# Moving a stage's opening into the stage before it, and writing out its loop, in a six-stage network on one core

### What does this kernel compute?

```python
def _L2_ffn_ref(x, norm_w, wq, keys, expert_down, expert_up):
    HEADS, DIM_KEY, K, NUM_KEYS = 8, 32, 16, 64
    inv = jax.lax.rsqrt(jnp.mean(x * x, axis=-1, keepdims=True) + EPS)
    x_norm = x * inv * norm_w
    q = (x_norm @ wq).reshape(B, T, HEADS, 2, DIM_KEY)
    sim = jnp.einsum('bthpd,hkpd->pbthk', q, keys)
    s1, i1 = jax.lax.top_k(sim[0], K)
    s2, i2 = jax.lax.top_k(sim[1], K)
    all_idx = (i1[..., :, None] * NUM_KEYS + i2[..., None, :]).reshape(B, T, HEADS, K * K)
    all_scores = (s1[..., :, None] + s2[..., None, :]).reshape(B, T, HEADS, K * K)
    final_scores, pk = jax.lax.top_k(all_scores, K)
    final_idx = jnp.take_along_axis(all_idx, pk, axis=-1)
    wd = expert_down[final_idx]
    wu = expert_up[final_idx]
    hidden = jnp.einsum('btd,bthkd->bthk', x_norm, wd)
    hidden = jax.nn.gelu(hidden, approximate=False)
    hidden = hidden * jax.nn.relu(final_scores)
    return jnp.einsum('bthk,bthkd->btd', hidden, wu)
...
t = t + _L2_attn_ref(_ln_t(t), ...)
t = t + _L2_ffn_ref(_ln_t(t), ...)
```

### What does the change do?

A new class, PeerFront, holds buffers and semaphores that live through both stages. The attention, given one, loads the query weights and the keys early, turns the keys, normalizes images 0 to 3 a second time (now with their attention added) in its iterations 11 to 14, makes the queries and scores of the first 256 tokens in iterations 12 and 13, and runs 13 slices of two groups each of the search in iterations 13 to 16. The expert stage's opening then normalizes six tiles, not eight, searches the six groups that are left, turns the table of expert_down between the normalization's steps, and takes the candidates' searches of the two tiles apart. Chunks 2 to 9 are written out one after the other.

```diff
--- before.py
+++ after.py
+class PeerFront:
+
+    NH, NK, DK, TOP = 8, 64, 32, 16
+    G16 = 2 * NH
+    TT, NTILE = 128, 2
+    CT = NTILE * TT
+    IMAGES = 4
+    PAIR = 2
+    QUERIES_AT = ((12, 10), (13, 0))
+    SCORES_AT = ((13, 2), (13, 4), (13, 6), (13, 8))
+    QUERIES_OUT_AT = ((12, 11), (13, 1))
+    SCORES_OUT_AT = ((13, 3), (13, 5), (13, 7), (13, 9))
+    SEARCH_AT = ((13, 5), (13, 7), (13, 9), (13, 11), (14, 3), (14, 5), (14, 9), (14, 11), (14, 11), (15, 5), (15, 9), (15, 11), (16, 5))
...
+    def slices(self):
+
+        PER = self.G16 // self.PAIR
+        return [(j // PER, self.PAIR * (j % PER)) for j in range(len(self.SEARCH_AT))]
...
+    AHEAD = front.IMAGES if front is not None else 0
...
+                if B <= n + LEAD_N < B + AHEAD:
+                    j = n + LEAD_N - B
+                    sp.wait_ge(normed, n + LEAD_N + 1)
+                    sp.dma_start(image(front.xn_dram.rearrange("k p t -> p k t"), j), xn[j % 2][:, :, :]).then_inc(front.stored, 16)
...
+            def turn_keys():
+                pe.wait_ge(front.w_in, 16 * 3)
+                for m in range(4):
+                    mm = nc.tensor.transpose(o_ps[:, m * front.NK:(m + 1) * front.NK], front.keys_n[:, m * P:(m + 1) * P],
+                                             ident[0:front.NK, 0:front.NK])
+                mm.then_inc(front.keys_turned, 1)
+
+            def front_queries(b):
+
+                if b == 0:
+                    pe.wait_ge(normed, B + 2)
+                    pe.wait_ge(v_ready, B)
+                else:
+                    pe.wait_ge(front.half_out, 1)
+                for m in (2 * b, 2 * b + 1):
+                    for j, (t0, cols) in enumerate(((0, HW), (HW, front.CT - HW))):
+                        o0 = (m - 2 * b) * front.CT + t0
+                        for k in range(KC):
+                            mm = nc.tensor.matmul(io_ps[0][:, o0:o0 + cols], front.wq[:, k, m * P:(m + 1) * P], xn[j][:, k, 0:cols],
+                                                  start=(k == 0), stop=(k == KC - 1))
+                mm.then_inc(front.half_done if b == 0 else front.q_done, 1)
+
+            def front_scores(t, b):
+
+                if b == 1:
+                    pe.wait_ge(front.half_out, t + 2)
+                elif t == 0:
+                    pe.wait_ge(front.q_ready, 1)
+                else:
+                    pe.wait_ge(front.sim_ready, 1)
+                for m in (2 * b, 2 * b + 1):
+                    o0 = (m - 2 * b) * 4 * front.NK
+                    mm = nc.tensor.matmul(io_ps[0][:, o0:o0 + 4 * front.NK], front.qt[:, m, t * front.TT:(t + 1) * front.TT],
+                                          front.keys_b[:, m, :], start=True, stop=True)
+                mm.then_inc(front.half_done if b == 0 else front.sim_done, 1)
...
-                    if i == MEAN_AT and i_n < B:
+                    if i == MEAN_AT and i_n < B + AHEAD:
...
+                    if front is not None:
+                        if (n, i) in front.QUERIES_AT:
+                            front_queries(front.QUERIES_AT.index((n, i)))
+                        if (n, i) in front.SCORES_AT:
+                            front_scores(*divmod(front.SCORES_AT.index((n, i)), 2))
...
+            def front_queries_out(b):
+                if b == 0:
+                    act.wait_ge(front.half_done, 1)
+                else:
+                    act.wait_ge(front.q_done, 1)
+                ins = nc.scalar.activation(front.qt[:, 2 * b:2 * b + 2, :], io_ps[0][:, 0:2 * front.CT].rearrange("p (m t) -> p m t", m=2), ACT.Copy)
+                ins.then_inc(front.half_out if b == 0 else front.q_ready, 1)
+
+            def front_scores_out(t, b):
+                if b == 0:
+                    act.wait_ge(front.half_done, t + 2)
+                else:
+                    act.wait_ge(front.sim_done, t + 1)
+                ins = nc.scalar.activation(front.sc[t][:, 8 * b:8 * b + 8, :], io_ps[0][:, :].rearrange("p (g k) -> p g k", g=8), ACT.Copy)
+                ins.then_inc(front.half_out if b == 0 else front.sim_ready, 1)
...
+            def keys_in():
+                dve.wait_ge(front.keys_turned, 1)
+                dve.wait_ge(front.keys_cleared, 1)
+                for q in range(4):
+                    rows = slice(32 * q, 32 * q + 32)
+                    ins = nc.vector.tensor_copy(front.keys_b[rows, :, q * front.NK:(q + 1) * front.NK],
+                                                o_ps[rows, 0:4 * front.NK].rearrange("p (m k) -> p m k", m=4))
+                ins.then_inc(front.keys_ready, 1)
+
+            def front_search(t, g0):
+
+                if g0 < front.G16 // 2:
+                    dve.wait_ge(front.half_out, t + 2)
+                else:
+                    dve.wait_ge(front.sim_ready, t + 1)
+                nc.vector.memset(front.pad[:, 1:2], 0.0)
+                groups = slice(t * front.G16 + g0, t * front.G16 + g0 + front.PAIR)
+                top16(nc, chain, front.pad, front.v16[:, groups, :], front.i16[:, groups, :],
+                      [front.sc[t][:, q, :] for q in range(g0, g0 + front.PAIR)])
+                if g0 + front.PAIR == front.G16:
+                    chain.wait()
+                    nc.vector.memset(front.pad[:, 2:3], 0.0).then_inc(front.halves_done, 1)
...
+                    if front is not None:
+                        for at, (t, g0) in zip(front.SEARCH_AT, front.slices()):
+                            if at == (n, i):
+                                front_search(t, g0)
...
         N = 392
-        NLN = NT // N
+        SKIP = front.IMAGES * HW // N
+        NLN = NT // N - SKIP
...
-            with eng.Fori(1, NCHUNK // 2 - 1) as i:
-                for p in range(2):
-                    chunk(2 * i + p, p, CT, CT)
+            for n in range(2, NCHUNK - 2):
+                chunk(n, n % 2, CT, CT)
...
             down(0)
+            sp.wait_ge(stored, 16 * front.IMAGES)
+            for p in range(2):
+                sp.dma_start(xc[p][:, :, :], xn_dram[:, :, p * CT:(p + 1) * CT].rearrange("k p t -> p k t")).then_inc(xc_in[p], 16)
             sp.wait_ge(d_in, 32)
             down(1)
-            for n in range(NLN):
+            for s in range(2, J // JS):
+                sp.wait_ge(d_in, 32 * s)
+                sp.wait_ge(w_turned, 4 * (s - 1))
+                down(s)
+                for n in range(2 * s - 4, 2 * s - 2):
+                    store(n)
+            for n in range(4, NLN):
                 store(n)
-            sp.wait_ge(d_in, 64)
-            sp.wait_ge(stored, 16 * NLN)
-            for p in range(2):
-                sp.dma_start(xc[p][:, :, :], xn_dram[:, :, p * CT:(p + 1) * CT].rearrange("k p t -> p k t")).then_inc(xc_in[p], 16)
-            for s in range(2, J // JS):
-                sp.wait_ge(w_turned, 4 * (s - 1) + 1)
-                down(s)
-                sp.wait_ge(d_in, 32 * (s + 1))
-            sp.wait_ge(q_done, 1)
+            sp.wait_ge(stored, 16 * (front.IMAGES + NLN))
...
+            def turn_down(s):
+
                 pe.wait_ge(d_in, 32 * (s + 1))
                 for r in range(4):
                     i = 4 * s + r
-                    if i >= 4:
-                        pe.wait_ge(w_out, i - 3)
+                    wait(pe, w_out, i - 3)
                     for jj in range(2):
                         for k in range(KC):
                             j = 2 * r + jj
                             mm = nc.tensor.transpose(x_ps[i % 4][:, (2 * jj + k) * P:(2 * jj + k + 1) * P],
                                                      stage[s % 2][:, j * C + k * P:j * C + (k + 1) * P], ident[:, :])
                     mm.then_inc(w_turned, 1)
+            for n in range(2):
+                mean(n)
+            for n in range(0, NLN, 2):
+                for m in (n, n + 1):
+                    variance(m)
+                for m in (n + 2, n + 3):
+                    if m < NLN:
+                        mean(m)
+                if n < NLN - 2:
+                    turn_down(n // 2)
+            for s in range(NLN // 2 - 1, J // JS):
+                turn_down(s)
...
+            def top_candidates(n, t, rows):
+
+                if t == 0:
+                    chain.wait()
+                    wait(dve, m_done, 4 * NHB * n)
+                dve.wait_ge(cand_ready, len(CAND) * (NTILE * n + t + 1))
+                nc.vector.memset(pad[:, 5 + t:6 + t], 0.0)
+                hs = slice(t * NH, (t + 1) * NH)
+                top16(nc, chain, pad, f16[0:rows, hs, :], p16[0:rows, hs, :], [cv[0:rows, h, :] for h in range(t * NH, (t + 1) * NH)])
...
-            top_halves(0, 0, TT)
+            t_left, g_left = front.slices()[-1]
+            g_left += front.PAIR
+            nc.vector.memset(pad[:, 1:2], 0.0)
+            groups = slice(t_left * G16 + g_left, (t_left + 1) * G16)
+            top16(nc, chain, pad, v16[:, groups, :], i16[:, groups, :], [sc[t_left][:, q, :] for q in range(g_left, G16)])
```

(87 more changed lines are left out.)

181 lines of the change are left out of this document (85 added, 96 removed).

### Where does the old version spend its time?

The page is one execution under the profiler, slowest core; times in us unless marked ns, Lnnn a source line. Parts: engine busy times, 40 slices in busy tenths (PEclk is TensorE's granted clock), DMA queues, the critical chain, the costliest instruction groups (busy, mean ns, idle before and its releaser), DMA issues. The chain is left out here.

```text
span 2259.5 us, 48836 instructions
## 1 busy us (share of the span) xinstructions
PE 1883.3 (83%) x17596; PEld 1535.4 (68%) x17596; DVE 1578.0 (70%) x6846; ACT 915.7 (41%) x2099; POOL 580.2 (26%) x793
## 2 busy tenths in 40 slices
PE   6496699997469989989889899899898799829995
PEld 3365588885268877878778778788787577615563
DVE  3433566663999999999999999999972777321112
ACT  1343255554363452543534534525422355312220
POOL 2002344432113404314224034042142210040211
PEclk8697799999779999999999999999998899759996
DMA  2232444432330000000000000000000433212434
GB/s 64 69 100 51 107 107 107 104 74 65 90 76 6 7 2 6 2 7 6 2 7 6 2 6 7 1 6 2 3 1 11 94 83 84 78 59 80 142 103 128
DMA packets 90428, 110.33 MB, mean 49 GB/s; under 512 B 27168, under 2 KB 79088, under 8 KB 89552
## 3 DMA queue, kind: packets, MB, share of 16 engines
q1 hardware_dynamic: 84672, 99.09, 16.8%
q0 software_dynamic: 3344, 6.53, 0.9%
q10 hardware_dynamic: 2176, 1.61, 0.2%
HBM read 69.84 MB, written 33.83 MB: 46 GB/s over the span
## 5 line engine op out<-in xcount | busy, mean ns | idle before, releaser
L1576 POOL TENSOR_TENSOR peer_g<-peer_g,peer_qt 128x512 f32<-128x512 f32 (+1 forms) x208 | 250.3, 1215 | 679.2 <-ACT peer_qt L1820 679.1
L1696 PE MATMUL peer_out_ps<-peer_g,peer_up 128*128 128x256 f32 (+1 forms) x1664 | 371.3, 385 | 0.0
L1651 PE MATMUL peer_x_ps<-peer_xc,peer_dt 128*128 128x256 f32 (+1 forms) x1664 | 357.4, 378 | 0.0
L1696 PEld LDWEIGHTS peer_out_ps<-peer_g,peer_up 128*128 128x128 f32 x1664 | 318.9, 199 | 44.2
L1651 PEld LDWEIGHTS peer_x_ps<-peer_xc,peer_dt 128*128 128x128 f32 x1664 | 311.4, 194 | 41.3
L1284 DVE TENSOR_REDUCE l_attn_mx<-l_attn_s_ps 98x4 f32<-98x392 f32 (+1 forms) x320 | 174.7, 559 | 141.1 <-PE l_attn_s_ps L1054 101.8
L1684 PE MATMUL peer_x_ps<-peer_oh_h,peer_oh_a 128*128 128x32 bf16 x3136 | 166.8, 178 | 58.9 <-DVE peer_oh_l L2067 55.0
L1820 ACT ACTIVATE peer_qt<-peer_x_ps 128x512 f32<-128x512 f32 (+1 forms) x208 | 119.1, 572 | 237.1 <-PE peer_x_ps L1651 220.2
L1684 PEld LDWEIGHTS peer_x_ps<-peer_oh_h,peer_oh_a 128*128 128x128 bf16 x3136 | 162.2, 97 | 69.9 <-DVE peer_oh_l L2067 28.6
L1205 ACT ACTIVATE l_attn_pt<-l_attn_st_ps 98x392 f32<-98x392 f32 x320 | 148.1, 491 | 144.0 <-PE l_attn_st_ps L1067 142.9
L2062 DVE TENSOR_TENSOR peer_oh_a<-peer_a_t,peer_iota_f 128x7168 bf16<-128x7168 bf16 x49 | 190.2, 3882 | 0.0
(11 more groups left out here) (335 smaller groups left out, 3598.9 us busy)
## 6 DMA issues: line engine op xcount, KB each, us to landing
moe_w<-in_L_ffn_w_dram SPq DMA_DIRECT2D x16, 1024.0 KB, 7.9
l_attn_pieces_q_dram<-l_attn_pieces_q SPq DMA_DIRECT2D x16, 294.0 KB, 4.1
l_attn_pieces_k_dram<-l_attn_pieces_k SPq DMA_DIRECT2D x16, 294.0 KB, 3.0
l_attn_stq<-l_attn_pieces_q_dram SPq DMA_DIRECT2D x16, 294.0 KB
l_attn_stk<-l_attn_pieces_k_dram SPq DMA_DIRECT2D x16, 294.0 KB
peer_g<-n_L_ffn_expert_down_dram SPq DMA_DIRECT2D x8, 512.0 KB
peer_up<-in_L_ffn_expert_up_dram SPq DMA_DIRECT2D x2, 2048.0 KB, 17.5
moe_expert_in<-l_blank SPq DMA_DIRECT2D x16, 197.5 KB
```

The source lines that it names most:

```text
L1576: nc.gpsimd.tensor_tensor(pair, pair, act_out[jp % 2][:, :, 0:cols], ALU.mult).then_inc(g_done, 1)
L1651: mm = nc.tensor.matmul(x_ps[b][:, jj * CT:jj * CT + cols], dt[:, k, 2 * jp + jj, :], xc[p][:, k, 0:cols], start=(k == 0), stop=(k == KC - 1))
L1696: mm = nc.tensor.matmul(out_ps[:, m * CT:m * CT + cols], up[:, j, m * P:(m + 1) * P], g[:, j, 0:cols], start=(j == 0), stop=(j == J - 1))
```

### How long did it take before?

| | before |
|---|---|
| time, median of 3 runs (lowest to highest) | 2265.22 us (2260.66 to 2265.61) |
| the profiled execution's own time | 2261.23 us |
| its span | 2259.5 us |
| TensorE busy | 1883.3 us (83%) |
| VectorE busy | 1578.0 us (70%) |
| ScalarE busy | 915.7 us (41%) |
| GpSimd busy | 580.2 us (26%) |
| instructions | 48836 |
| mean granted clock of TensorE | 0.905 of full speed |

### Faster or slower?

The edit saved 0.91% of the run time.

The kernel after takes 2244.76 us (median of 5 runs, 2242.76 to 2249.64), the kernel before 2265.22 us (median of 5, 2260.66 to 2275.53): a ratio of 0.9909, 95% interval 0.9881 to 0.9938, 20.5 us less. In the median four more microseconds lie between the kernels; stages that the change does not touch scatter by as much from one execution to the next (the attention began between 195.3 and 204.0 us of the span in the seven executions profiled for this study).

A forecast was written before the change was run, and what follows sets the result against it. It took VectorE to set the end of the expert stage's opening, with TensorE mostly waiting. Sum: 2265 - 35 (opening) - 6 (loop) + 12 (work moved into the attention) = 2236 us, range 2223 to 2252.

The forecast's parts named there:

- 92 to 57: Opening of the expert stage, on VectorE: 92 us before, 57 after the change, so 35 us less.
- its terms: New opening on VectorE: about 5 us to first centred tiles, 5.5 six groups, 10.9 centring and scaling, 4 waiting, 31.9 unchanged rest.
- The forecast of 6 us: Loop of chunks: writing them out saves 6 us, part of VectorE's 20.1 us wait for turned codes over twelve chunk starts.
- The step that was mis-sized: Attention: 26 moved groups add 24 us of VectorE, of which half, 12 us, was counted as cost.
- the bad case: Attention: 24 us of searches and some 12 of TensorE nearly all on its chain, plus stalls; about 2272 us; slower had 0.04.
- The other side: Nearly all moved work on the attention's chain, longer instruction stream stalling engines a few us: about 2272 us; slower had 0.04.

### Why was the prediction right in its direction and its gain too large?

**What made the kernel faster.** The main cause is that the expert stage's opening was a serial chain, mostly on VectorE (busy 76.8 of its 92 us; TensorE, which the prediction had mostly waiting, was busy half of the time), and a good third of that chain now runs earlier: from the end of the attention to the first big one-hot, 92.3 us became 58.0, 34.3 us less. Against the same opening in another execution, which lasted 96.2 us, it is 38.2. The forecast was 92 to 57, by the sum of what stays on VectorE, and its terms came out as well: 6.6 us to the first search (5 forecast), 5.6 for six groups (5.5), 13.8 for centring and scaling with their wait (14.9), 32.1 for candidates, codes and turning (31.9). The largest part is the search ahead: with the same kernel but all 32 groups searched in the opening, it lasted 77.8 us, so the 26 groups were worth 19.8 (22.4 where the queries and scores were shortened as well), and that kernel took 2259.07 us, 0.36% less than before, where the full change takes 0.91% off. Another 13.3 us are the keys, queries and scores, which are ready when the opening begins: the first search starts 6.6 us after the attention's end, not 19.9.

**The loop.** The forecast of 6 us for writing out chunks 2 to 9 held in its number: the stretch from the first to the last one-hot went from 1062.1 to 1055.8 us, and to 1055.3 with that edit alone, which by itself made the kernel 0.26% faster. Each jump back of the loop had cost 1.3 us (periods of 89.7 to 89.9 us against 88.45), and each chunk inside the loop 0.3. The size was partly luck: it was given without a sum, as a share of VectorE's wait of 20.1 us for the turned codes, and that wait fell only to 16.9, half of the 6.3 us. What the longer periods are made of beyond it is not shown. The Trainium skill, "Runtime: NRT & Kernel Launch", section "Instruction fetch mechanics", says that prefetch of instructions is sequential and a taken branch out of the present window stalls the engine. The trace agrees as far as it goes: the longest periods stand at the jumps, though no row shows the fetch itself, and the written-out program loaded no more instructions (2.23 MB against 2.34 on the largest instruction queue).

**The step that was mis-sized** is the price of the moved work in the attention: half of 24 us of searches, 12 us, where 23.6 was measured. It was too small, and it was counted from the searches alone, which make up 3 to 6 of the 23.6.

- The searches were cheap for their length. A slice of two groups takes 2.1 us, so 13 slices are 27 us of VectorE, yet they cost the attention 3.3 us when only they were removed, and 5.9 with the queries and scores shortened as well. VectorE had been mostly idle there (busy 34.9 of 79 us from 466 to 545 us before): near the end its wait of 5.25 us before one normalization became 0.92, filled with searches, and the last two steps between additions are 11.96 and 8.85 us after and 11.95 and 8.53 before. The cost stands in the iterations before, where a slice delays a normalization for which TensorE waits 2.47 us.
- TensorE's added work was named among what the change adds, but got a price only in the bad case and none in the sum. It stands in line with the attention's matmuls in two iterations where TensorE has hardly an idle moment: queries and scores take 9.1 us there, and putting six short matmuls in their place (so that queries and scores are not computed) shortened the attention by 4.6 us, and by 7.2 with the searches away.
- The rest was named too, as keys and four images' normalization, and given no price: 3.3 us before the first addition, where query weights and keys are loaded and turned early (1.3 came back with the loads two iterations later), 2.9 us in two iterations that only normalize two images more, and 3.0 later.
- About 4.5 us can come without the change. TensorE's granted clock fell to half in the tail of the attention after (0.53 from 531 to 545 us). It did so too in the kernel with only the chunks written out (0.53 from 526.5 to 537 us), whose attention is unchanged and lasted 350.3 us against 345.8: 3.9 us more in the step where the clock fell, and 0.6 before the first addition. Why it stayed at full speed in the profiled execution before is open. So is whether the change moves or lengthens the fall, which after stands one step earlier and lasts 13.6 us, not 10.2 as in the unchanged attention. The Trainium skill, "TensorE: Matmul & The Clock Gate", section "What's actually happening", says of a kernel's start that the number of matmuls run at the lower clock varies from run to run of the same kernel. Here the same instructions in the middle of a kernel differ in this way: 10.2 us at the lower clock in one execution and none in the other.

The parts for the attention, each by one comparison between runs: loads and keys 2.7, second normalization and other copies 5.9, searches with queries and scores 10.5, the clock 3.9, and 0.6 of scatter before the first addition; together 23.6 us. The runs that price the first three all show the fall of the clock, for unequal times (10 to 17 us), and the clock's price is that of the kernel with only the chunks written out, so one or two microseconds of each may belong to another.

**The other side.** That nearly all of the moved work would stand on the attention's chain, 36 us and a few more for the longer program, did not come: the stretch of the chunks got shorter when they were written out, and 23.6 us is two thirds of the 36. Its 2272 us does not come out of its terms either: 2265 - 35 - 6 + 36 is 2260, which leaves 12 us to stalls that were called a few. The median of 2244.8 us lies within the range of 2223 to 2252, and the forecast gain of 29 us was 1.4 times the measured 20.5. It was 1.8 times the 16.5 us between the two profiled executions; no row shows in which stages the 4 us lie that the medians add, so that nearness to the forecast is not the sum's doing.

### What carries over to other kernels?

When a stage's serial opening is moved into the tail of the stage before, price it on each engine by itself: 27 us of work on an engine that is idle there cost 3 to 6, while 9 us on the engine that is busy there cost 5 to 7. Price the small parts too: loads, turned keys, four normalizations and copies cost 8.6 us together. It seems best to place such slices in iterations where the host engine waits anyway, and behind, not ahead of, the operation that the busiest engine waits for; no run here moved them, so this is advice and not a result. A loop on the engines whose body takes 177 us (two chunks) still paid 1.3 us at each jump and 0.3 per chunk, worth a look where the program's length allows writing it out.

### What was not expected of the hardware?

The clock of TensorE fell to half in the tail of this attention in six of seven profiled executions and not in the seventh, that of the kernel before. Between two whose instructions there are the same it cost 3.9 us in the step where it fell, so a single pair of traces can charge it to a change that need have no part in it. Writing out eight chunks, with no other edit, made the program shorter as executed (47916 instructions against 48836). The wait of TensorE for one delayed normalization, 2.47 us, was the same to the hundredth with the queries shortened (ending at 530.25 us there and at 531.13 after), which marks it as VectorE's queue and not TensorE's work.
